# Adjacency loop of a graph-network kernel: VectorE's instructions of a round in another order

## The chip, the cores and the metric

The kernel runs on one core of a Trainium2 chip. The metric is the device time of one execution in microseconds (us). A core has five engines that run their own instruction streams side by side: TensorE (PE in the profile, its weight loads PEld), VectorE (DVE), ScalarE (ACT), GpSimd (POOL) and SyncE (SP), which issues most transfers here. They are ordered by semaphores alone: an instruction adds to one when it ends, and an engine waits until one has reached a value. That also holds for two instructions of the same engine: where the second reads what the first wrote, the program waits in between.

## The reference

Two graph networks run one after the other on 3125 nodes and 103125 edges, which are sorted by destination:

```
h = relu(layernorm(x));  x = x + GCN(h, src, dst)             # 4 layers, symmetric normalisation
h = relu(layernorm(x));  x = x + RGCN(h, src, dst, edge_type) # 3 layers, 16 relations, mean per relation
```

A GCN layer needs, for every destination node, the weighted sum of its sources' rows. The kernel turns the edge list into a dense matrix of edge counts once ("adjacency", held in `arena`), and the GCN layers then multiply with it. The loop that builds this matrix is what the change touches. It also computes, on the side, tables (`pull`, `slot_keys`) that the second network reads later.

## The kernel before

The program is a chain of stages with a barrier behind each: preparation, slots, relation counts, norm, adjacency (`build_adjacency`), GCN layers, relations. The adjacency stage takes the edges in 101 rounds of 8 tiles of 128 edges, in two groups (G = 2) of 4 tiles. Every engine runs its own loop over the rounds, two rounds per pass so that buffers alternate (`par`); the first two and the last three rounds stand outside the loop, which makes 98 rounds in it. The order within each engine is written out by hand. In one round r:

- VectorE, `keys(r + 2)`: copies the numbers of 8 tiles from `columns` into `stage` (L828), makes 8 one-hots of the destinations' keys, `oh_k` (L832, 128x500), and the one of 8 source one-hots that ScalarE does not make (L837, `oh_s`, 128x128).
- ScalarE, `sources(r + 2)`: the other 7 source one-hots from `stage` (L906, L910).
- TensorE, `turn(r + 1)`: two groups of 4 matmuls of `oh_s` with `oh_k` (L955), which give the edge counts of a window of 20 nodes.
- ScalarE, `take(r)`: copies the two groups' counts from PSUM to `counts` (L918).
- VectorE, `adds(r)`: adds them to the matrix at a place that depends on the data (L867, two additions; the places come from registers, loaded for two rounds at a time in the even one).
- VectorE, `slot_hots(r + 1)`: copies 4 tiles of slot numbers into `slot_stage` (L843) and makes 4 slot one-hots, `oh_slot` (L846, 128x896). There is one set of these.
- TensorE, `place(r + 1)`: 8 matmuls with them (L964). ScalarE, `take_placed`: copies the result to `valued` (L925, L926).
- VectorE, `ones(r)` (L853): a 0/1 table `put` from it, which SP stores to `pull`; TensorE's `slot_keys` (L973 to L979) and VectorE's (L858) read the slots' keys.

VectorE's waits: `s_st` and `s_s2` for its own copies, `s_ad` for its own last addition, `s_gm` for the placing, `s_mm` for the counting, `s_ct`, `s_gv` for ScalarE, `s_put` for the store, `s_key` and `s_src` for those who read `stage`.

In the trace, `h`, `work`, `lnbuf`, `rows`, `wts` and `csig` are the memories in which these buffers lie.

Of the kernel before, what the change touches and what calls it, by code (L numbers as in the profile page):

```python
# [6 lines left out]
ALU = mybir.AluOpType  # L7
# [3 lines left out]
P = 128  # L11
NODES, EDGES = 3125, 103125
BLOCKS = -(-NODES // P)
NPAD = BLOCKS * P
WIN = 20
RWIN = 19
TILES = -(-EDGES // P)
GT = 4
# [546 lines left out]
def zero_adjacency(e, p, b0, b1):  # L565

    return e.memset(p.arena[:, b0 * NPAD:b1 * NPAD].bitcast(F32), 0.0)
# [168 lines left out]
AT = 8  # L736
ASCAL = 7
# [33 lines left out]
def build_adjacency(p, t):  # L771
# [5 lines left out]
    G = AT // GT  # L777
    ROUNDS = EDGE_TILES // AT
    WIDE = BLOCKS * WIN
    d = p.d  # L780
    adj = p.arena[:, :].rearrange("p (b n) -> p b n", b=BLOCKS)
    p.live.append(p.saved)
    s_go, s_z, s_src, s_key, s_mm, s_ct, s_ad, s_st, s_df = (p.sem(n) for n in (
        "saves_landed", "zeroed", "sources", "keys", "outer", "counts", "added", "staged", "away"))
    s_s2, s_slot, s_gm, s_gv, s_cv, s_km, s_sk, s_put, s_out = (p.sem(n) for n in (
        "slots_staged", "slots", "placed", "placed_taken", "ones_kept", "slot_keys", "slot_keys_kept", "pull_stored",
        "keys_stored"))
# [3 lines left out]
    @block.sync  # L791
    def _(e):
        e.sem_inc(s_put, 16)
        with e.Fori(0, ROUNDS) as i:
            e.wait_ge(s_cv, i + 2)
            e.dma_start(d["pull"][bass.ds(i, 1)].rearrange("g p n -> p (g n)"), t.put).then_inc(s_put, 16)
        e.wait_ge(s_sk, ROUNDS + 2)
        e.dma_start(d["slot_keys"][:, :], t.keys_of_slots).then_inc(s_out, 16)
        e.wait_ge(s_put, 16 * ROUNDS + 16)
        e.wait_ge(s_out, 16)  # L800
# [7 lines left out]
    @block.vector  # L808
    def _(e):
        v = Tally(s_ad)  # L810
        v.inc(e.memset(t.ones_h, 1.0))
        e.wait_ge(s_go, 1)
        zero_adjacency(e, p, 5, NORM_TO).then_inc(s_z, 1)
        e.wait_ge(s_z, 2)
        for b in range(BLOCKS):
            v.inc(e.tensor_copy(adj[:, b, b * P:(b + 1) * P], p.ident[:, :]))
        e.wait_ge(s_ad, v.n)
        n0 = v.n
        regs = [e.alloc_register(f"adj_base{k}") for k in range(2 * G)]
        e.sem_inc(s_st)  # L820
        e.sem_inc(s_cv)
        e.sem_inc(s_sk, 2)

        def keys(r, par):

            e.wait_ge(s_key, r * NKEY + 1)
            e.wait_ge(s_src, r + 1)
            e.tensor_copy(t.stage[:, par, :, :], t.columns[:, :, bass.ds(r * AT, AT)]).then_inc(s_st, 1)  # L828
            e.wait_ge(s_st, r + 2)
            e.wait_ge(s_mm, r * G + 1)  # L830
            for k in range(AT):
                e.tensor_scalar(t.oh_k[par][:, k, :], t.iota_h[:, 0:WIDE], t.stage[:, par, 1, k:k + 1], None,  # L832
                                ALU.is_equal).then_inc(s_key, 1)
                if k >= ASCAL:
                    if not (isinstance(r, int) and r < 2):
                        e.wait_ge(s_gm, r)
                    e.tensor_scalar(t.oh_s[par][:, k, :], t.iota_h[:, 0:P], t.stage[:, par, 0, k:k + 1], None,  # L837
                                    ALU.is_equal).then_inc(s_key, 1)

        def slot_hots(r):  # L840

            e.wait_ge(s_gm, r + 1)
            e.tensor_copy(t.slot_stage, t.slot_key[:, :, bass.ds(r * GT, GT)]).then_inc(s_s2, 1)  # L843
            e.wait_ge(s_s2, r + 1)
            for k in range(GT):
                e.tensor_scalar(t.oh_slot[k], t.iota_h, t.slot_stage[:, 0, k:k + 1], t.slot_stage[:, 1, k:k + 1],  # L846
                                ALU.is_equal, ALU.mult).then_inc(s_slot, 1)

        def ones(r):

            e.wait_ge(s_gv, r * 2 + 2)
            e.wait_ge(s_put, r * 16 + 16)
            e.tensor_scalar(t.put, t.valued, 0.0, None, ALU.is_gt).then_inc(s_cv, 1)  # L853

        def slot_keys(r, par):

            e.wait_ge(s_km, r + 2)
            e.tensor_scalar(t.keys_of_slots[:, bass.ds(r * SLOT_TILES, SLOT_TILES)],  # L858
                            p.psum[:, 5 + 2 * par, KEY_AT:KEY_AT + SLOT_TILES], -1.0, None, ALU.add).then_inc(s_sk, 1)

        def adds(r, par, before):

            for g in range(G):
                base = e.snap(regs[par * G + g], min_val=0, max_val=NODES - 1)
                e.wait_ge(s_ct, r * G + g + 2 * G + 1)
                at = adj[:, :, bass.ds(base, WIN)]
                e.tensor_tensor(at, t.counts[par * G + g].rearrange("p (b w) -> p b w", b=BLOCKS), at, ALU.add).then_inc(s_ad, 1)  # L867
                e.wait_ge(s_ad, before + g + 1)

        e.sem_inc(s_key)  # L870
        keys(0, 0)
        slot_hots(0)
        keys(1, 1)
        with e.Fori(0, (ROUNDS - 3) // 2) as i:
            for par in range(2):
                r = i * 2 + par
                keys(r + 2, par)
                if par == 0:
                    e.load(regs, t.gbase[0:1, bass.ds(i * 2 * G, 2 * G)])
                adds(r, par, r * G + n0)  # L880
                slot_hots(r + 1)
                ones(r)
                slot_keys(r, par)
        for r in range(ROUNDS - 3, ROUNDS):
            if r % 2 == 0:
                n = min(2 * G, GPAD - r * G)
                e.load(regs[0:n], t.gbase[0:1, r * G:r * G + n])
            if r + 2 < ROUNDS:
                keys(r + 2, r % 2)
            adds(r, r % 2, r * G + n0)  # L890
            if r + 1 < ROUNDS:
                slot_hots(r + 1)
            ones(r)
            slot_keys(r, r % 2)

    @block.scalar
    def _(e):
# [1740 lines left out]
```

## Time and profile before

| | |
|---|---|
| median of 3 runs | 3589.85 us (3589.71 to 3590.92) |
| the profiled execution, device time | 3591.14 us |
| its span in the trace | 3589.4 us |
| granted TensorE clock, mean of the span | 0.936 |
| busy share of the span: PE, DVE, ACT, POOL | 77%, 62%, 37%, 34% |
| the adjacency loop's stretch | about 222 to 879 us |

The span is from the first to the last instruction in the trace; the device time holds 1.7 us more around it. Busy times are sums of durations, and durations of neighbours can overlap by a little, so a share near 90% of a stretch can be a full engine.

### The profile page before, as it was taken

Reading aid. Unit: us, or ns where it says so; the run is one execution under the profiler, and the core shown is the slowest. Engines: PE = TensorE matmul, PEld = TensorE weight load, DVE = VectorE, ACT = ScalarE, POOL = GpSimd, SP = SyncE. Lnnn points to the kernel's source line nnn. Section 1 sums busy time; section 2 is a strip of 40 time slices with the busy share of each in tenths; the row PEclk is TensorE's granted clock in tenths of the full one; section 3 lists DMA queues with packets and bytes.
Section 4 is the critical chain, followed back from the end, with each engine's and each line's share of the span. In section 5 each row is a group of like instructions: output and inputs, shape, how many; then the busy total and the mean of one; then the engine's idle time right before and its main releaser. Section 6 shows DMA issues by size and latency. Waiting matters only on the chain.

```text
span 3589.4 us, 81047 instructions
## 1 busy us (share of the span) xinstructions
PE 2766.2 (77%) x24551; PEld 1811.8 (50%) x24552; DVE 2234.7 (62%) x7930; ACT 1325.7 (37%) x2936; POOL 1221.7 (34%) x1269
## 2 busy tenths in 40 slices
PE   3346666666889997688888887888888878888887
PEld 1323333333555666455555555555555655555555
DVE  6688888886645346356555654556556555655655
ACT  0147777775322220333333333333333233333332
POOL 2020000000000000355555554555555455555554
PEclk9569888888999998899999998999999989999999
DMA  0010000001111002644444444444444444444442
GB/s 24 19 57 36 36 36 36 36 36 57 45 30 52 14 26 82 180 118 121 118 123 117 119 111 117 118 123 117 120 122 117 116 123 116 119 121 118 120 122 79
DMA packets 240377, 313.35 MB, mean 87 GB/s; under 512 B 41585, under 2 KB 213724, under 8 KB 240268
## 3 DMA queue, kind: packets, MB, share of 16 engines
q1 hardware_dynamic: 199596, 225.59, 23.8%
q0 software_dynamic: 40672, 86.39, 8.5%
q8 instruction: 58, 0.95, 0.1%
q14 instruction: 51, 0.42, 0.0%
HBM read 268.23 MB, written 43.59 MB: 87 GB/s over the span
## 4 chain that ended last, share of the span: by engine, by line
PE 24%; DMA 13%; issue 10%; DVE 5%; another core or an unknown queue 4%; POOL 3%; ACT 1%; DVEq 0%; SPq 0%; POOLq 0%; ACTq 0%
DMA arena<-pair,arena 12%; PE psum L2264 7%; PE psum L2277 7%; PE psum L2288 4%; PE psum L2241 4%; POOL arena L2181 3%; DVE arena L2453 2%; DVE arena L2449 1%; PE psum L2254 1%; DVE arena L2459 1%; DVE arena L2489 0%; PE psum L2215 0%; PE psum L2222 0%; DMA arena<-in_gbase 0%
## 5 line engine op out<-in xcount | busy, mean ns | idle before, releaser
L2181 POOL DMA_INDIRECT arena<-pair,arena x1212 | 1163.4, 960 | 965.1 <-DMA h<-h 472.1
L2459 DVE SCALAR_TENSOR_TENSOR arena<-psum,arena,work 128x304 f32<-128x304 f32 x606 | 428.5, 708 | 729.2 <-DMA h<-h 612.5
L2395 ACT ACTIVATE arena<-psum 128x512 f16<-128x512 f32 x303 | 180.8, 597 | 1249.0 <-remote 993.9
L2277 PE MATMUL psum<-arena 128*128 128x304 f16 x3939 | 563.8, 294 | 6.2 <-issue 4.2
L2241 PE MATMUL psum<-arena 128*32 128x256 f16 x7272 | 401.5, 278 | 208.1 <-issue 195.0
L2453 DVE TENSOR_SCALAR arena<-arena 128x304 f16<-128x304 f16 x2121 | 482.3, 300 | 0.0
L2264 PE MATMUL psum<-arena 128*128 128x304 f16 x2424 | 373.4, 297 | 136.0 <-DMA arena<-pair,arena 109.4
L2277 PEld LDWEIGHTS psum<-arena 128*128 128x128 f16 x3939 | 361.2, 98 | 180.7 <-issue 64.7
L2288 PE MATMUL psum<-arena 128*128 128x152 f32 (+1 forms) x2496 | 377.5, 297 | 4.1 <-DVE arena L2459 3.6
L2241 PEld LDWEIGHTS psum<-arena 128*32 128x32 f16 x7272 | 168.2, 94 | 405.4 <-issue 386.1
L1225 PE MATMUL psum<-arena,h 128*128 128x512 f16 x1250 | 347.7, 384 | 19.5 <-DMA h<-h 19.5
L2392 ACT ACTIVATE arena<-psum 128x1024 f16<-128x1024 f32 x303 | 308.7, 1019 | 141.5 <-PE psum L2241 51.2
L2288 PEld LDWEIGHTS psum<-arena 128*128 128x128 f32 x2496 | 347.2, 194 | 16.1 <-DVE arena L2459 3.9
L2264 PEld LDWEIGHTS psum<-arena 128*128 128x128 f16 x2424 | 214.4, 98 | 266.6 <-issue 182.2
L1037 POOL DMA_DIRECT2D h<-h x9 | 8.3, 925 | 929.7 <-issue 668.0
L2449 DVE TENSOR_SCALAR arena<-arena 128x304 f16<-128x304 f16 x1212 | 280.6, 295 | 32.9 <-ACT arena L2352 19.0
L964 PE MATMUL psum<-h,work 128*128 128x512 f16 (+1 forms) x404 | 136.0, 426 | 204.6 <-DVE work L846 204.6
L1226 PE MATMUL psum<-arena,h 128*128 128x128 f16 x1250 | 275.9, 221 | 0.0
L906 ACT ACTIVATE work<-h 128x128 f16<-128x128 f16 x707 | 216.5, 395 | 0.1
L1225 PEld LDWEIGHTS psum<-arena,h 128*128 128x128 f16 x1250 | 123.5, 99 | 169.0 <-DMA h<-h 20.3
L2489 DVE TENSOR_TENSOR arena<-arena,psum 128x19 f32 x606 | 105.8, 175 | 104.8 <-PE psum L2288 16.6
L2398 ACT ACTIVATE arena<-psum 64x128 f16<-64x128 f32 x606 | 159.7, 263 | 7.4
(288 smaller groups left out, 3309.0 us busy)
## 6 DMA issues: line engine op xcount, KB each, us to landing
work<-inverse SPq DMA_DIRECT2D x606, 152.0 KB
arena<-pull SPq DMA_DIRECT2D x303, 224.0 KB
pull<-rows SPq DMA_DIRECT2D x101, 224.0 KB
arena<-pair,arena POOLq DMA_INDIRECT x1212
h<-work SPq DMA_DIRECT2D x8, 640.0 KB
h<-h POOLq DMA_DIRECT2D x8, 640.0 KB, 6.6
pair<-arena SPq DMA_DIRECT2D x12, 256.0 KB
x_pad<-arena SPq DMA_DIRECT2D x1, 1600.0 KB, 7.2
```

Of the source, the lines that this page charges most:

```text
L906: e.activation(t.away[:, k, :], t.iota_h[:, 0:P], ACT.Abs, bias=t.stage[:, par, 0, k:k + 1], scale=-1.0).then_inc(s_df, 1)
L1225: e.matmul(bank[:, at:at + 512], wt, adj[:, b, i * GN:i * GN + 512], start=a, stop=z)
L1226: m = e.matmul(bank[:, at + 512:at + GN], wt, adj[:, b, i * GN + 512:i * GN + GN], start=a, stop=z)
L2181: e.indirect_dma_start(out=t.msg[:, j, k].rearrange("p h f -> p (h f)"), out_offset=None, in_=d[f"pair_{l}"].rearrange("n h f -> n (h f)") ...
L2241: m = e.matmul(p.psum[CAP * (b % 4):CAP * (b % 4) + CAP, GATHER + c // 2, c % 2 * 2 * RF:(c % 2 + 1) * 2 * RF], t.pull[:, slot, b * CAP:(b ...
L2264: m = e.matmul(p.psum[:, 0, 0:KEYS], t.msg[:, j % TP, tile, half, :], t.oh[:, j % 2, tile, :], start=(tile == 0 and half == 0), stop=(tile ...
L2277: m = e.matmul(p.psum[:, 1, 0:KEYS], t.smsg[:, j % 2, tile, half, :], t.soh[:, j % 2, tile, :], start=(tile == 0 and half == 0), stop=(til ...
L2288: m = e.matmul(p.psum[:, OUT + h, 0:n], t.wr[:, r, :], t.agg[h][:, r, :, :].rearrange("p g w -> p (g w)")[:, 0:n], start=(r == 0), stop=(r ...
L2392: e.activation(t.smsg[:, q, 0:4].rearrange("p k h f -> p (k h f)"), p.psum[:, GATHER:GATHER + 2, :].rearrange("p b n -> p (b n)"), ACT.Cop ...
L2449: e.tensor_scalar(t.oh[:, j % 2, k, :], t.iota[:, 0:KEYS], t.keys[:, j * GT + k:j * GT + k + 1], None, ALU.is_equal).then_inc(s_oh, 1)
L2453: e.tensor_scalar(t.soh[:, j % 2, c, :], t.iota[:, 0:KEYS], t.skeys[:, at:at + 1], None, ALU.is_equal).then_inc(s_oh, 1)
L2459: e.scalar_tensor_tensor(t.agg[h % 2][:, :, k % BATCH, :], p.psum[:, k % 2, 0:KEYS].rearrange("p (r w) -> p r w", r=REL), t.back[:, l:l + ...
```

## The change

`keys` is cut into `staged` (the copy into `stage`), `keys` (the 8 key one-hots) and `last_sources` (the source one-hot); `slot_hots` into `slot_staged` (the copy into `slot_stage`) and `slot_hots`; `adds` into two calls of `add`. The calls of a round are then put in another order: the key one-hots, the first addition, the slot copy, the source one-hot, the second addition, the slot one-hots, the copy into `stage` for round r + 3, `ones`, `slot_keys`. The wait for the last addition stands in front of the next addition, and no longer behind each one; one such wait is added at the end of the stage. The source one-hot has no wait of its own for the placing now, since the slot copy in front of it has the same one. The bodies of the other engines are the same.

```diff
-        def keys(r, par):
+        def staged(r, par):
 
             e.wait_ge(s_key, r * NKEY + 1)
             e.wait_ge(s_src, r + 1)
             e.tensor_copy(t.stage[:, par, :, :], t.columns[:, :, bass.ds(r * AT, AT)]).then_inc(s_st, 1)
+
+        def keys(r, par):
+
             e.wait_ge(s_st, r + 2)
             e.wait_ge(s_mm, r * G + 1)
             for k in range(AT):
                 e.tensor_scalar(t.oh_k[par][:, k, :], t.iota_h[:, 0:WIDE], t.stage[:, par, 1, k:k + 1], None,
                                 ALU.is_equal).then_inc(s_key, 1)
-                if k >= ASCAL:
-                    if not (isinstance(r, int) and r < 2):
-                        e.wait_ge(s_gm, r)
-                    e.tensor_scalar(t.oh_s[par][:, k, :], t.iota_h[:, 0:P], t.stage[:, par, 0, k:k + 1], None,
-                                    ALU.is_equal).then_inc(s_key, 1)
-
-        def slot_hots(r):
+
+        def last_sources(r, par):
+
+            for k in range(ASCAL, AT):
+                e.tensor_scalar(t.oh_s[par][:, k, :], t.iota_h[:, 0:P], t.stage[:, par, 0, k:k + 1], None,
+                                ALU.is_equal).then_inc(s_key, 1)
+
+        def slot_staged(r):
 
             e.wait_ge(s_gm, r + 1)
             e.tensor_copy(t.slot_stage, t.slot_key[:, :, bass.ds(r * GT, GT)]).then_inc(s_s2, 1)
+
+        def slot_hots(r):
+
             e.wait_ge(s_s2, r + 1)
...
-        def adds(r, par, before):
-
-            for g in range(G):
-                base = e.snap(regs[par * G + g], min_val=0, max_val=NODES - 1)
-                e.wait_ge(s_ct, r * G + g + 2 * G + 1)
-                at = adj[:, :, bass.ds(base, WIN)]
-                e.tensor_tensor(at, t.counts[par * G + g].rearrange("p (b w) -> p b w", b=BLOCKS), at, ALU.add).then_inc(s_ad, 1)
-                e.wait_ge(s_ad, before + g + 1)
+        def add(r, par, g):
+
+            base = e.snap(regs[par * G + g], min_val=0, max_val=NODES - 1)
+            e.wait_ge(s_ct, r * G + g + 2 * G + 1)
+            e.wait_ge(s_ad, r * G + g + n0)
+            at = adj[:, :, bass.ds(base, WIN)]
+            e.tensor_tensor(at, t.counts[par * G + g].rearrange("p (b w) -> p b w", b=BLOCKS), at, ALU.add).then_inc(s_ad, 1)
...
         with e.Fori(0, (ROUNDS - 3) // 2) as i:
             for par in range(2):
                 r = i * 2 + par
                 keys(r + 2, par)
                 if par == 0:
                     e.load(regs, t.gbase[0:1, bass.ds(i * 2 * G, 2 * G)])
-                adds(r, par, r * G + n0)
+                add(r, par, 0)
+                slot_staged(r + 1)
+                last_sources(r + 2, par)
+                add(r, par, 1)
                 slot_hots(r + 1)
+                staged(r + 3, 1 - par)
                 ones(r)
                 slot_keys(r, par)
```

The first two and the last three rounds are put in the same order.

```order
L828 COPY h<-h 128x16
L829 REGISTER_ALU
L830 ISA
L832 TENSOR_SCALAR h<-h 128x500 x8
L837 TENSOR_SCALAR work<-h 128x128
L879 ISA
L879 TENSOR_LOAD work
L864 ISA
L867 ISA
L867 TENSOR_TENSOR arena<-h,arena 128x25x20
```

The same engine and round in the changed kernel, from the key one-hots (L835 there) to the source one-hot (L841), with the first addition (L874) and the slot copy (L847) between them:

```order
L835 TENSOR_SCALAR h<-h 128x500 x8
L891 ISA
L891 TENSOR_LOAD work
L870 ISA
L872 REGISTER_ALU
L874 ISA
L874 TENSOR_TENSOR arena<-h,arena 128x25x20
L847 ISA
L847 COPY lnbuf<-h 128x8
L841 TENSOR_SCALAR work<-h 128x128
```

The source one-hot has gone from in front of the first addition to behind it, and the copy into `stage` no longer stands in front of the key one-hots.

VectorE before, from the second addition of that round to `slot_keys`:

```order
L867 TENSOR_TENSOR arena<-h,arena 128x25x20
L868 REGISTER_ALU
L843 ISA
L843 COPY lnbuf<-h 128x8
L846 TENSOR_SCALAR h<-h,lnbuf 128x896 x2
L846 TENSOR_SCALAR work<-h,lnbuf 128x896 x2
L851 REGISTER_ALU
L852 ISA
L853 TENSOR_SCALAR rows<-wts 128x896
L858 ISA
L858 TENSOR_SCALAR h<-psum 128x7
```

The same place in the changed kernel (slot one-hots L853, copy into `stage` L828, `ones` L860, `slot_keys` L865):

```order
L874 TENSOR_TENSOR arena<-h,arena 128x25x20
L853 TENSOR_SCALAR h<-h,lnbuf 128x896 x2
L853 TENSOR_SCALAR work<-h,lnbuf 128x896 x2
L826 ISA
L828 ISA
L828 COPY h<-h 128x16
L858 REGISTER_ALU
L859 ISA
L860 TENSOR_SCALAR rows<-wts 128x896
L865 ISA
L865 TENSOR_SCALAR h<-psum 128x7
```

The slot copy has left the place between the second addition and the slot one-hots, and the copy into `stage` stands between these and `ones`.

## Rows read from the trace of the kernel before

**Rows 1.** Stretch; busy us (count) of PE, PEld, DVE, ACT, POOL; clock, DMA, GB/s:

```profile
240.00:860.00 620.00, 422.29 (x2882) 203.46 (x2881) 538.96 (x1825) 479.97 (x1154) 0.00 (x0) 0.88 0.10 36
```

**Rows 2.** Copies of L828 there: ns min/median/max, first and last start:

```profile
L828 DVE COPY h<-h x96: 161/166/170, 244.0 to 857.7; 128x16 f32 x96
```

**Rows 3.** VectorE, one round: start, duration, instruction [idle before, releaser]:

```profile
507.75 0.17 DVE L828 COPY h<-h 128x16 f32 x1
508.05 2.16 DVE L832 TENSOR_SCALAR work<-h 128x500 f16<-128x500 f16 x8
510.12 0.25 DVE L837 TENSOR_SCALAR work<-h 128x128 f16<-128x128 f16 x1
510.29 0.50 DVE L867 TENSOR_TENSOR arena<-work,arena 128x500 f16 x1
511.02 0.50 DVE L867 TENSOR_TENSOR arena<-work,arena 128x500 f16 x1 [0.23 <-DVE arena L867]
511.69 0.17 DVE L843 CAST lnbuf<-h 128x8 f32 x1 [0.16 <-DVE arena L867]
511.89 0.94 DVE L846 TENSOR_SCALAR h<-h,lnbuf 128x896 f16<-128x896 f16 x2
...
513.59 0.39 DVE L853 TENSOR_SCALAR rows<-wts 128x896 f16<-128x896 f16 x1
513.89 0.16 DVE L858 TENSOR_SCALAR h<-psum 128x7 f32 x1
513.96 0.17 DVE L828 COPY h<-h 128x16 f32 x1
```

**Rows 4.** Waits from 240 to 860 us: total us, times, longest:

```profile
PE psum L964 <- DVE work L846: 197.7, 96, 2.6
...
DVE arena L867 <- DVE arena L867: 22.6, 96, 0.2
DVE work L837 <- PE psum L964: 15.3, 32, 0.6
```

**Rows 5.** Busy time and granted clock of two single rounds, columns as in Rows 1:

```profile
243.80:249.90 6.10, 6.07 (x16) 2.40 (x17) 4.47 (x17) 3.45 (x10) 0.00 (x0) 0.50 0.10 38
251.30:257.40 6.10, 3.68 (x30) 1.91 (x30) 5.54 (x20) 5.16 (x14) 0.00 (x0) 1.00 0.10 38
```

**Rows 6.** TensorE, columns as in Rows 3: both clocks, the exception, the last:

```profile
243.83 1.03 PE L964 MATMUL psum<-h,work 128*128 128x512 f16 x2 [2.55 <-DVE work L846]
...
249.99 0.29 PE L973 MATMUL psum<-csig,wts 128*128 128x1 f16 x6
...
251.30 0.60 PE L964 MATMUL psum<-h,work 128*128 128x512 f16 x2 [0.85 <-DVE work L846]
...
254.52 0.29 PE L973 MATMUL psum<-csig,wts 128*128 128x1 f16 x6
...
625.34 1.03 PE L964 MATMUL psum<-h,work 128*128 128x512 f16 x2 [1.78 <-DVE work L846]
...
863.59 0.60 PE L964 MATMUL psum<-h,work 128*128 128x512 f16 x2 [2.42 <-DVE work L846]
```

**Rows 7.** VectorE's first addition of an even round behind a waiting source one-hot:

```profile
247.75 0.51 DVE L867 TENSOR_TENSOR arena<-h,arena 128x500 f16 x1 [0.46 <-issue]
```

**Rows 8.** VectorE in the unrolled rounds, second addition and slot copy:

```profile
867.02 0.45 DVE L867 TENSOR_TENSOR arena<-h,arena 128x500 f16 x1 [0.22 <-DVE arena L867]
867.51 0.17 DVE L843 CAST lnbuf<-h 128x8 f32<-128x8 f16 x1
```

**Rows 9.** ScalarE from one copy of placed slots to the next:

```profile
866.44 0.60 ACT L925 ACTIVATE wts<-psum 128x512 f16<-128x512 f32 x1 [1.85 <-PE psum L964]
...
871.61 0.60 ACT L925 ACTIVATE wts<-psum 128x512 f16<-128x512 f32 x1
```

**Rows 10.** VectorE's last two `ones`:

```profile
874.68 0.39 DVE L853 TENSOR_SCALAR rows<-wts 128x896 f16<-128x896 f16 x1
...
877.95 0.40 DVE L853 TENSOR_SCALAR rows<-wts 128x896 f16<-128x896 f16 x1 [1.84 <-ACT wts L926]
```

More of the change, by code:

```diff
@@ L859, in slot_keys @@
                             p.psum[:, 5 + 2 * par, KEY_AT:KEY_AT + SLOT_TILES], -1.0, None, ALU.add).then_inc(s_sk, 1)
-        def adds(r, par, before):
-            for g in range(G):
-                base = e.snap(regs[par * G + g], min_val=0, max_val=NODES - 1)
-                e.wait_ge(s_ct, r * G + g + 2 * G + 1)
-                at = adj[:, :, bass.ds(base, WIN)]
-                e.tensor_tensor(at, t.counts[par * G + g].rearrange("p (b w) -> p b w", b=BLOCKS), at, ALU.add).then_inc(s_ad, 1)
-                e.wait_ge(s_ad, before + g + 1)
+        def add(r, par, g):
[4 more added lines that the diff above has]
+            e.tensor_tensor(at, t.counts[par * G + g].rearrange("p (b w) -> p b w", b=BLOCKS), at, ALU.add).then_inc(s_ad, 1)
         e.sem_inc(s_key)
+        staged(0, 0)
+        slot_staged(0)
         keys(0, 0)
+        last_sources(0, 0)
         slot_hots(0)
+        staged(1, 1)
         keys(1, 1)
+        last_sources(1, 1)
+        staged(2, 0)
         with e.Fori(0, (ROUNDS - 3) // 2) as i:
@@ L884, in _ @@
         for r in range(ROUNDS - 3, ROUNDS):
-            if r % 2 == 0:
+            par = r % 2
+            if r + 2 < ROUNDS:
+                keys(r + 2, par)
+            if par == 0:
                 n = min(2 * G, GPAD - r * G)
                 e.load(regs[0:n], t.gbase[0:1, r * G:r * G + n])
+            add(r, par, 0)
+            if r + 1 < ROUNDS:
+                slot_staged(r + 1)
             if r + 2 < ROUNDS:
-                keys(r + 2, r % 2)
-            adds(r, r % 2, r * G + n0)
+                last_sources(r + 2, par)
+            add(r, par, 1)
             if r + 1 < ROUNDS:
                 slot_hots(r + 1)
+            if r + 3 < ROUNDS:
+                staged(r + 3, 1 - par)
             ones(r)
-            slot_keys(r, r % 2)
+            slot_keys(r, par)
+        e.wait_ge(s_ad, ROUNDS * G + n0)
     @block.scalar
```

## Prediction, made before the changed kernel ran

> **What bounds the kernel now.** Only the adjacency loop is touched, so I read its stretch alone. The table of windows first [rows 1]: over 620 us VectorE is the busiest engine, and none is full (539 us VectorE, 480 ScalarE, 422 TensorE). Then the program's beat: the copy into `stage` at L828 comes 96 times between 244.0 and 857.7 us [rows 2], 613.7 / 95 = 6.46 us a round, and the loop has 98 rounds. Then one round of VectorE in order of time [rows 3]. Read it by the distances between starts. Where an instruction reads nothing of the one in front of it, it starts before that one has ended: L858 follows L853 after 0.30 us although L853 lasts 0.39, L867 follows L837 after 0.17 (0.25 long), and L828 follows L858 after 0.07 (0.16 long). Where it waits for the one in front, it starts after that one's end: L832 0.30 behind the copy (0.17 long), the second addition 0.73 behind the first (0.50 long), L843 0.67 behind the second (0.50 long), L846 0.20 behind L843 (0.17 long). The handover between the additions stands 96 times [rows 4]. So VectorE is the chain that sets the round, and these four handovers lie on it.
>
> TensorE adds to it from outside. It waits for the slot one-hots in all 96 rounds, 197.7 us [rows 4], and in 43 of 99 rounds its matmuls for placing and counting took over 3.6 us instead of 3.2. The granted clock of such a round was 0.50 (1.2 GHz), of a quiet one 1.00 (2.4 GHz) [rows 5]. Before the slow ones TensorE had been idle for 2.55 us (the first) to 2.42 (the last) [rows 6]; idles under 2.2 us were followed by 40 quiet rounds and one slow one, behind 1.78 us [rows 6], idles over 2.2 us by 42 slow and 16 quiet ones. Slow rounds lasted 6.86 us on average, quiet ones 6.11. In a slow round the placing ends late, VectorE waits for it in front of L837 (32 times, 15.3 us [rows 4]), and behind that wait the register load of the even rounds is bare: 0.46 us "issue" [rows 7].
>
> **The change, part by part.** No instruction is added or removed but register arithmetic; ScalarE, TensorE and SP issue what they did, and no DMA moves. The terms are those of the round in [rows 3], 6.21 us long.
> 1. The copy for the round after next now stands behind the slot one-hots, with `ones` and `slot_keys` between it and its readers. It costs its own slot, 0.07 (nearest row: L858 in front of it, as short, and 0.07 to the next). Its readers come 0.07 + 0.30 + 0.07 = 0.44 later, more than the 0.30 that the handover took. L832 saves 0.30 - 0.07 = 0.23.
> 2. Between the additions now stand the slot copy and the last source one-hot. By slots: the first addition 0.50 - 0.08 (the overlap seen behind L853 and L837) = 0.42, the copy 0.07, the one-hot 0.17, in all 0.66. By the handover: 0.50 plus the 0.16 seen behind an addition at L843, also 0.66. So 0.66 for 0.73, and both instructions vanish from where they stood: the one-hot's 0.17 in front of the first addition, and the copy's handover below.
> 3. The second addition had 0.67 + 0.20 = 0.87 to the slot one-hots; now only its slot, 0.42.
> The new round: eight key one-hots 2.07, 0.66, 0.42, four slot one-hots 1.70, copy 0.07, `ones` 0.30, `slot_keys` 0.07: 5.29 for 6.21, a saving of 0.92. The additions are longer here than usual; the average quiet round of 6.11 becomes 5.19, call it 5.20.
>
> The unshown spacings have two ends. If each addition and copy overlapped nothing, but cost its length and 0.04 (L843 behind an addition in the unrolled rounds, 867.51 against 867.02 + 0.45 [rows 8]), the additions would be 0.54 + 0.21 + 0.29 = 1.04 apart, 0.54 would follow, and the copy would take 0.21: 0.38 + 0.12 + 0.14 = 0.64 more, a round of 5.84. At the other end VectorE stops mattering and ScalarE sets the round. I take the slots as seen, because three pairs in [rows 3] overlap and none without a wait does not.
>
> What is late next: ScalarE. From one L925 to the next, with no wait shown in front of the second, it took 871.61 - 866.44 = 5.17 us [rows 9]. That is just under 5.20, so it follows VectorE with hardly any slack; if that row still holds a short wait, its own round is shorter, and at the least some 5.0. TensorE needs 3.22 for its matmuls at 2.4 GHz (251.30 to 254.52 [rows 6]) and some 0.46 for the slot keys. In a round of 5.20 its idle shrinks from some 2.4 to about 1.5 us, under every idle that came before a slow round. So I expect the clock to stay at 2.4 GHz and the 0.35 us by which 6.46 exceeds 6.11 to go too. The wait for the placed slots also moves behind the first addition, 0.4 us later, and under it only one copy, one one-hot and one addition queue.
>
> Two covers were looked at. The store of `put` must land before the next `ones`: in the last rounds two of them stood 3.27 us apart and the second waited for ScalarE, not for the store [rows 10], so 5.20 leaves room. The additions of a round need ScalarE's counts: these are copied in front of L925. The waits of before show no addition waiting for them [rows 4]; with 5.17 against 5.20 ScalarE just keeps up, and if it does not, VectorE waits for it and the round becomes ScalarE's.
>
> **The sum.** 98 rounds x (6.46 - 5.20) = 123.5 us; nothing is counted for the rounds outside the loop. The profiled execution took 3591.1 us (span 3589.4), so 3467.6; the median of the runs is 1.3 lower, and I say 3467. A measurement of this kernel tells some 0.2% (7 us) from no change.
>
> **A rule against it.** The Trainium skill, VectorE: DVE Perf Modes, section "The DRAIN you can't avoid", says that after each operation the next one does not start until the pipe has emptied, and that leaving out semaphores between chained operations saves nothing. By it the change would gain nothing here. The trace does not agree for these instructions, see the overlap of 0.09 behind L853 [rows 3].
>
> **Rivals.**
> A (0.74): as above, a round of 5.0 to 5.35: 3448 to 3482.
> B (0.10): the clock still falls in 43 of 99 rounds. Each costs 6.86 - 6.11 = 0.75, or 0.33 a round: 5.53, 98 x 0.93 = 91, 3500. For it: one fall behind only 1.78 us; against it: 40 quiet rounds behind short idles.
> C (0.05): the register load of every even round is bare, since it now stands directly in front of the first addition: 0.46 [rows 7] in 49 rounds, 23 us of the gain lost, 3490. Against: eight one-hots of 2.07 us lie in front of it, and in quiet rounds it shows nothing.
> D (0.05): the spacings at the costly end, 5.84: 98 x 0.62 = 61, 3530.
> E (0.03): nothing is won, since an instruction costs the same with or without a wait in front of it; then the round stays 6.46 and the time 3590.
> F (0.03), slower: TensorE stays at 1.2 GHz and becomes the bound. Placing and counting take 249.99 - 243.83 = 6.16 at that clock [rows 6], with the slot keys 6.62, with a handover 6.7: 98 x 0.24 = 24 us slower, 3615. It decides only if over five rounds in six are slow ((6.46 - 5.20) / (6.7 - 5.20) = 0.84).
>
> The range 3448 to 3505 holds A, B and C and leaves D, E and F out, about 1 in 10; I keep it since A's low end is ScalarE's bound and its high end meets C's. Faster is A to D, 0.94; the same is E, 0.03; slower F, 0.03.
>
> **What would show it.** The copy at L828 should come every 5.2 us or so; the addition's second start 0.58 to 0.68 behind its first, with the slot copy and the one-hot between them; slot one-hots 0.35 to 0.42 behind the second addition; no wait at the slot copy; granted clock of the stretch near 1.00 against 0.88 [rows 1]; TensorE's idle near 1.5 us a round; ScalarE's wait in front of L925 nearly gone. I am wrong if VectorE waits for ScalarE in front of the additions in most rounds, if slow rounds persist, or if the distance from one instruction to an unrelated one is its full length.

## Result: 3.6% faster, and the profile after

| | before | changed |
|---|---|---|
| median of 8 runs | 3590.63 us (3583.82 to 3592.13) | 3459.27 us (3455.52 to 3464.42) |
| ratio of the times | | 0.9637, 95% interval 0.9626 to 0.9647 |
| profiled execution, its span | 3591.14, 3589.4 | 3457.37, 3455.6 |
| forecast | | 3467 (3448 to 3505) |

The span fell by 133.8 us. The stage's last transfer (the store of `slot_keys`) starts at 749.5 us instead of 879.1, so 129.6 of them are in the touched loop and around it; the remaining 4 lie in later stages whose code is the same, and are no more than the runs differ among themselves.

The loop's stretch in the trace of the changed kernel, columns as in [rows 1]:

```profile
240.00:740.00 500.00, 357.15 (x2910) 185.46 (x2910) 500.00 (x1844) 483.71 (x1168) 0.00 (x0) 1.00 0.12 45
```

and the copies of L828 in it, as in [rows 2]:

```profile
L828 DVE COPY h<-h x98: 154/169/191, 235.4 to 735.4; 128x16 f32 x98
```

The round is 500.0 / 97 = 5.15 us, where it was 6.46. VectorE is busy 500.00 of 500.00 us (539 of 620 before), and TensorE's granted clock is 1.00 (2.4 GHz) instead of 0.88. One round of VectorE, to be held against [rows 3]; here L835 are the key one-hots, L874 the additions, L847 the slot copy, L841 the source one-hot, L853 the slot one-hots, L860 `ones`, L865 `slot_keys`:

```profile
503.61 0.17 DVE L828 COPY h<-h 128x16 f32 x1
503.69 0.39 DVE L860 TENSOR_SCALAR rows<-wts 128x896 f16<-128x896 f16 x1
503.99 0.16 DVE L865 TENSOR_SCALAR h<-psum 128x7 f32 x1
504.07 2.16 DVE L835 TENSOR_SCALAR work<-h 128x500 f16<-128x500 f16 x8
506.13 0.50 DVE L874 TENSOR_TENSOR arena<-work,arena 128x500 f16 x1
506.51 0.16 DVE L847 CAST lnbuf<-h 128x8 f32 x1
506.57 0.25 DVE L841 TENSOR_SCALAR work<-h 128x128 f16<-128x128 f16 x1
506.77 0.52 DVE L874 TENSOR_TENSOR arena<-work,arena 128x500 f16 x1
507.16 0.92 DVE L853 TENSOR_SCALAR h<-h,lnbuf 128x896 f16<-128x896 f16 x2
507.99 0.93 DVE L853 TENSOR_SCALAR work<-h,lnbuf 128x896 f16<-128x896 f16 x2
508.84 0.17 DVE L828 COPY h<-h 128x16 f32 x1
```

No row has an idle time in brackets. Every instruction starts before the one in front of it has ended: the copy costs 0.08, the additions start 0.64 apart (0.73 before), the slot one-hots follow the second after 0.39 (0.87 before). The waits from 240 to 740 us, against [rows 4]:

```profile
PE psum L989 <- DVE work L853: 142.4, 97, 1.6
PEld psum L998 <- ACT wts L951: 8.9, 48, 0.3
ACT wts L950 <- issue: 0.6, 4, 0.2
```

VectorE is not among those who wait. TensorE waits for the slot one-hots 1.47 us a round (142.4 / 97; it was 197.7 / 96 = 2.06), never more than about 1.6, and ScalarE's waits for the placing are gone. Before, from 240 to 860 us, they were:

```profile
ACT wts L925 <- PE psum L964: 127.1, 90, 2.6
```

Two of TensorE's longest idles, beside [rows 6]:

```profile
503.83 0.60 PE L989 MATMUL psum<-h,work 128*128 128x512 f16 x2 [1.54 <-DVE work L853]
...
509.06 0.60 PE L989 MATMUL psum<-h,work 128*128 128x512 f16 x2 [1.55 <-DVE work L853]
```

### The profile page after: what moved, and what is told of

Same layout as the page of the kernel before. It is cut to its first block, busy times and chain, and to the rows that moved or that the text cites. A ratio compares the mean times of both kernels' runs of the same rounds, so it can differ in the third digit from the quotient of the medians.

```text
span 3455.6 us, 80954 instructions
## 1 busy us (share of the span) xinstructions
PE 2686.4 (78%) x24551; PEld 1781.4 (52%) x24552; DVE 2191.6 (63%) x7930; ACT 1322.5 (38%) x2936; POOL 1221.6 (35%) x1269
## 4 chain that ended last, share of the span: by engine, by line
PE 27%; DMA 12%; issue 11%; DVE 4%; POOL 4%; another core or an unknown queue 3%; ACT 1%; DVEq 0%; SPq 0%; POOLq 0%; ACTq 0%
DMA arena<-pair,arena 12%; PE psum L2289 8%; PE psum L2302 7%; PE psum L2313 5%; PE psum L2266 5%; POOL arena L2206 4%; DVE arena L2478 1%; PE psum L2279 1%; DVE arena L2474 1%; DVE arena L2484 1%; PE psum L2240 1%; DVE arena L2514 0%; PE psum L2247 0%; PE psum L2365 0%
## 5 line engine op out<-in xcount | busy, mean ns | idle before, releaser
L2266 PE MATMUL psum<-arena 128*32 128x256 f16 x7272 | 394.4, 278 | 190.4 <-issue 174.0
L989 PE MATMUL psum<-h,work 128*128 128x512 f16 (+1 forms) x404 | 110.8, 356 | 145.6 <-DVE work L853 145.6
```

Of the source, the lines that this page charges most:

```text
L2266: m = e.matmul(p.psum[CAP * (b % 4):CAP * (b % 4) + CAP, GATHER + c // 2, c % 2 * 2 * RF:(c % 2 + 1) * 2 * RF], t.pull[:, slot, b * CAP:(b ...
```

## Experiments

The theory: each wait of VectorE for its own last result costs time because nothing stands in between, and TensorE's longer idle costs its clock on top. The rivals: only the wait for the placing and the clock pay; or only the order pays and the semaphore waits are free; or ScalarE, not VectorE, sets the new round. These runs were on three chips where the kernel before takes 3555 to 3561 us instead of 3590, so each time is held against the kernel before on the same chip, and rounds are compared in the trace. In each, the round is the distance from the first to the last of the rows shown, divided by their number less one.

**The copy into `stage` alone moved ahead** (in the kernel before):

```diff
                 slot_hots(r + 1)
+                staged(r + 3, 1 - par)
                 ones(r)
                 slot_keys(r, par)
```

> The kernel before, with only the copy into stage moved behind the slot one-hots of the round ahead. Theory (each handover on VectorE is paid, the clock follows TensorE's idle): the copy's handover goes, 0.23 us a round, so at least 98 x 0.23 = 23 us less, 3568; TensorE's idle in quiet rounds falls from 2.45 to about 2.2 us, where slow rounds begin, so some of the 34 us that the low clock costs may go as well, down to 3534. Rival (only the wait for the placed slots and the clock pay, VectorE's handovers are hidden): 3590, unchanged.

Measured: 3538.6 against 3561.0, ratio 0.9939 (0.9919 to 0.9959), 22 us less. L828 in the trace of this run:

```profile
L828 DVE COPY h<-h x98: 164/168/171, 237.2 to 845.0; 128x16 f32 x98
```

607.8 / 97 = 6.27 us a round, 0.19 less; in the rounds with TensorE at 2.4 GHz 5.90 for 6.13. The clock stayed at 0.88, and the slow rounds that remained took 6.77 (6.86 before), which is why the average gained less. So where the clock is high this handover was paid in full, alone, and the rival by which VectorE's handovers are hidden is out.

**The copy put back** (in the changed kernel):

```diff
+                staged(r + 2, par)
                 keys(r + 2, par)
...
                 slot_hots(r + 1)
-                staged(r + 3, 1 - par)
                 ones(r)
```

> The changed kernel with the copy into stage put back directly in front of the key one-hots. Theory: that handover returns alone, 0.23 us a round, 5.39 instead of 5.16: 3459 + 22 = 3481, and the granted clock of the loop stays at 1.00, since TensorE's idle is about 1.7 us. Rival (ScalarE is the bound of the changed loop, so VectorE has room): 3459 to 3465.

Measured: 3469.0 against 3561.0, ratio 0.9746 (0.9727 to 0.9765). The round is 0.37 longer than the changed kernel's, not 0.23, and the granted clock is 0.91, not 1.00; the expectation of the clock missed. L828, the stretch, and TensorE ahead of a round at low clock:

```profile
L828 DVE COPY h<-h x98: 156/166/179, 235.9 to 772.2; 128x16 f32 x97, 128x16 f32<-128x16 f32 x1
```

```profile
240.00:740.00 500.00, 379.38 (x2703) 182.12 (x2704) 479.55 (x1717) 447.12 (x1085) 0.00 (x0) 0.91 0.11 41
```

```profile
296.27 0.81 PE L987 MATMUL psum<-h,work 128*128 128x512 f16 x2 [1.66 <-DVE work L853]
296.87 1.06 PE L987 MATMUL psum<-work 128*128 128x512 f16 x2
```

Two 512-column matmuls take 1.06 here and 0.59 at the high clock: the clock fell behind an idle of only 1.66 us. Whether this explains the other 0.14 was asked next.

**The same, with TensorE kept busy:** 12 short matmuls a round fill part of its idle; nothing reads them.

```diff
+        def filler(par):
+            for k in range(12):
+                e.matmul(p.psum[:, 4 + 2 * (1 - par), 0:104], t.iota_h[:, 0:P], t.iota_h[:, 0:104], start=True, stop=True)
...
                 slot_keys(r, par)
+                filler(par)
                 place(r + 1, 1 - par)
```

> The changed kernel with the copy into stage back in front of the key one-hots (its own run took 5.53 us a round, 0.37 more than the changed kernel, where the handover alone is 0.23, and TensorE's clock fell again behind idles from 1.66 us), and with 12 short matmuls (128 x 104) a round in TensorE's idle, whose results nothing reads. Theory (the excess of 0.14 a round is the low clock): granted clock 1.00, no slow round, 5.39 a round, some 14 us less than without the matmuls. Rival (the copy's place costs more than its handover): 5.53 stays, with the clock at 1.00.

Measured: 3450.8 against 3555.4, ratio 0.9692 (0.9668 to 0.9716): more work and 0.5% less time than without it. The clock is 1.00 and the round (710.5 - 241.6) / 87 = 5.39:

```profile
L865 DVE TENSOR_SCALAR h<-psum x88: 150/161/178, 241.6 to 710.5; 128x7 f32 x88
```

So the copy's place costs its handover, 5.39 - 5.15 = 0.24, and the rest was the clock.

**The kernel before with TensorE kept busy:** 24 such matmuls in the same place, VectorE as it was.

```diff
                 slot_keys(r, par)
+                filler(par)
                 place(r + 1, 1 - par)
```

> The kernel before, with 24 short matmuls (128 x 104) a round between the slot keys and the placing, into a PSUM bank that the placing overwrites; they fill about 1.3 us of TensorE's idle and nothing reads them. Theory: the granted clock of the loop rises from 0.88 to near 1.00, slow rounds go, the round falls from 6.46 to about 6.11: 98 x 0.35 = 34 us less, 3556, with VectorE's four handovers as they were. Rival (the clock is a consequence and costs nothing, or the fillers hold up the placing): 3590 or more.

Measured: 3529.1 against 3561.0, ratio 0.9908 (0.9890 to 0.9927), 32 us less. The clock is 1.00, no round is slow:

```profile
240.00:740.00 500.00, 397.99 (x4412) 247.46 (x4411) 452.57 (x1549) 408.44 (x981) 0.00 (x0) 1.00 0.10 37
```

```profile
L828 DVE COPY h<-h x98: 160/164/171, 236.7 to 831.4; 128x16 f32 x97, 128x16 f32<-128x16 f32 x1
```

594.7 / 97 = 6.13 us a round. The added matmuls, and the idle that is left behind them:

```profile
503.51 1.27 PE L984 MATMUL psum<-h 128*128 128x104 f16 x24
506.07 0.60 PE L964 MATMUL psum<-h,work 128*128 128x512 f16 x2 [1.29 <-DVE work L846]
```

The low clock cost the kernel before 6.46 - 6.13 = 0.33 us a round; the remaining 0.98 to 5.15 are VectorE's own.

**The new order, but each wait behind its writer** (in the changed kernel):

```diff
             e.tensor_copy(t.stage[:, par, :, :], t.columns[:, :, bass.ds(r * AT, AT)]).then_inc(s_st, 1)
+            e.wait_ge(s_st, r + 2)
...
-            e.wait_ge(s_st, r + 2)
...
             e.tensor_copy(t.slot_stage, t.slot_key[:, :, bass.ds(r * GT, GT)]).then_inc(s_s2, 1)
+            e.wait_ge(s_s2, r + 1)
...
-            e.wait_ge(s_s2, r + 1)
...
-            e.wait_ge(s_ad, r * G + g + n0)
...
+            e.wait_ge(s_ad, r * G + g + n0 + 1)
```

> The changed kernel's order of instructions, but each of the four waits right behind the instruction that it waits for (the copy into stage, the first addition, the slot copy, the second addition). Theory (what pays is that work stands between writer and wait): 0.07 becomes 0.30 behind the copy, 0.35 becomes 0.60 behind each addition, 0.07 becomes 0.21 behind the slot copy, in all 0.87 a round: 6.03, 3459 + 85 = 3544, and with an idle of TensorE around 2.3 us the low clock may come back, up to 3575. Rival (the order pays, since the wait for the placed slots has moved behind the first addition and the clock stays up; the semaphore waits cost nothing): 3459 to 3470.

Measured: 3531.6 against 3561.0, ratio 0.9917 (0.9899 to 0.9935); a round of 601.4 / 97 = 6.20, where 6.03 was expected. VectorE in it:

```profile
L828 DVE COPY h<-h x98: 164/168/172, 236.7 to 838.1; 128x16 f32 x98
```

```profile
502.70 0.17 DVE L828 COPY h<-h 128x16 f32 x1
503.09 0.39 DVE L860 TENSOR_SCALAR rows<-wts 128x896 f16<-128x896 f16 x1 [0.22 <-DVE h L828]
503.40 0.16 DVE L865 TENSOR_SCALAR h<-psum 128x7 f32 x1
503.68 2.17 DVE L835 TENSOR_SCALAR h<-h 128x500 f16<-128x500 f16 x8
```

The instructions are those of the changed kernel in the same order; only the places of the waits differ, and that is 1.05 us a round. `ones` starts 0.39 behind the copy instead of 0.08, although it does not read it. The 0.17 over the forecast lies behind `slot_keys`, where the key one-hots start after 0.28 in this round and 0.19 on average instead of 0.08, and in the 0.39, for which I had put 0.30; behind the second addition it was less than forecast, 0.49 for 0.60. One thing I had not looked for: the clock was 0.88 again, but slow rounds took 6.23 and quiet ones 6.18. In this order, with the slot copy behind the first addition, and in a round of this length low clock costs almost nothing; in the order before, in a round about as long, it cost 0.75 a slow round.

**One source one-hot from ScalarE to VectorE** (in the changed kernel):

```diff
-ASCAL = 7
+ASCAL = 6
```

> The changed kernel with 6 instead of 7 source one-hots made by ScalarE and two instead of one by VectorE. Theory (VectorE alone sets the round): VectorE gets 0.17 more, 5.15 becomes 5.32, some 16 us more, unless TensorE's longer idle (1.47 becomes 1.64) brings back slow rounds, then a little more. Rival (ScalarE sets the round, VectorE fills up to it): ScalarE loses 0.31 and a part of L935's 1.04, the round stays at 5.15 or falls to 5.0.

Measured: 3447.1 against 3555.4, ratio 0.9685 (0.9661 to 0.9710); the round (714.5 - 241.2) / 89 = 5.32, with 6 slow rounds of 97 behind idles from 1.67 us:

```profile
L865 DVE TENSOR_SCALAR h<-psum x90: 145/151/207, 241.2 to 714.5; 128x7 f32 x90
```

VectorE got 0.17 more and the round grew by 0.17. VectorE sets it.

**One short activation more on ScalarE** (in the changed kernel; its result is not used):

```diff
+            e.activation(t.scratch96, t.iota_h[:, 0:96], ACT.Abs, bias=t.stage[:, par, 0, 0:1], scale=-1.0)
             for k in range(ASCAL):
```

> The changed kernel with one more activation a round on ScalarE (128 x 96, its result is read by nobody), some 0.30 us. Theory (ScalarE follows VectorE with under 0.1 us to spare): ScalarE becomes the bound, the round is 5.15 + 0.30 less that slack, 5.35 to 5.45, and VectorE waits in front of its additions. Rival (ScalarE has room): 5.15 stays.

Measured: 3442.6 against 3555.4, ratio 0.9675 (0.9651 to 0.9699); the round (710.6 - 241.8) / 89 = 5.27. ScalarE shows what the activation costs, from its start to the next:

```profile
L866 DVE TENSOR_SCALAR h<-psum x90: 154/160/170, 241.8 to 710.6; 128x7 f32 x90
```

```profile
503.08 0.39 ACT L931 ACTIVATE work<-h 128x96 f16<-128x96 f16 x1
503.34 2.15 ACT L933 ACTIVATE work<-h 128x128 f16<-128x128 f16 x7
```

0.26 were added and the round grew by 0.12. VectorE now waits in front of the first addition, which starts on average 0.37 behind the last key one-hot instead of 0.26. So ScalarE has 0.14 us to spare in the changed kernel and needs 5.27 - 0.26 = 5.01 a round itself. The round came out a little under the expected 5.35 to 5.45.

**`ones` on GpSimd** (in the changed kernel):

```diff
+        with e.Fori(0, ROUNDS) as r:
+            held(e, s_gv, r * 2 + 2, passed)
+            held(e, s_put, r * 16 + 16, passed)
+            e.tensor_scalar(t.put, t.valued, 0.0, None, ALU.is_gt).then_inc(s_cv, 1)
...
-                ones(r)
```

> The changed kernel with the operation for ones (128 x 896, SBUF to SBUF) on GpSimd, which is idle in this loop. VectorE loses 0.30 a round. Theory: VectorE would need 4.85, but ScalarE, just behind, sets 5.03 to 5.15, so at most 12 us less than the changed kernel, 0 at the least. Rival (GpSimd and VectorE get in each other's way): VectorE's own instructions grow longer, or the operation on GpSimd takes longer than a round, and the round grows beyond 5.15.

Measured: 3564.9 against 3555.4, ratio 1.0022 (1.0009 to 1.0034): the whole gain is lost, and the rival holds. The round is 633.2 / 97 = 6.53 us:

```profile
L832 DVE COPY h<-h x98: 155/161/165, 236.1 to 869.3; 128x16 f32 x98
```

GpSimd, and VectorE at the same time:

```profile
500.67 2.56 POOL L811 TENSOR_SCALAR rows<-wts 128x896 f16<-128x896 f16 x1 [2.59 <-ACT wts L947]
```

```profile
500.85 1.54 DVE L857 TENSOR_SCALAR h<-h,lnbuf 128x896 f16<-128x896 f16 x2
502.31 1.59 DVE L857 TENSOR_SCALAR work<-h,lnbuf 128x896 f16<-128x896 f16 x2
503.81 0.16 DVE L832 COPY h<-h 128x16 f32 x1
```

Two slot one-hots take 1.46 us beside it instead of 0.84, and all four 2.96 instead of 1.68: in this round VectorE gave up 0.30 and lost 1.28. TensorE's idle grew, from 1.55 us at the longest to over 2.5 in more than half of the rounds, and its clock fell to 0.87; how much of the loss is the clock's was not taken apart.

**Both copies on GpSimd**, a round ahead, and the eighth key one-hot between the additions; the changed kernel ran again beside it:

```diff
+        def copies(r, par):
+            if not (isinstance(r, int) and r < 2):
+                held(e, s_key, (r - 1) * NKEY + 1, passed)
+                held(e, s_src, r + 1, passed)
+            e.tensor_copy(t.stage[:, par, :, :], t.columns[:, :, bass.ds(r * AT, AT)]).then_inc(s_st, 1)
+            if not (isinstance(r, int) and r < 2):
+                held(e, s_slot, (r - 1) * GT, passed)
+            e.tensor_copy(t.slot_stage[par], t.slot_key[:, :, bass.ds(r * GT, GT)]).then_inc(s_s2, 1)
...
                 add(r, par, 0)
-                slot_staged(r + 1)
                 last_sources(r + 2, par)
                 add(r, par, 1)
-                slot_hots(r + 1)
-                staged(r + 3, 1 - par)
+                slot_hots(r + 1, 1 - par)
```

> The changed kernel itself, on the same chip as the run beside it, as its yardstick: a round of 5.15 us and a ratio to the kernel before near 0.964, whatever the chip's own level.

> The changed kernel with both copies on GpSimd (slot_stage twice, so that they run a round ahead), and the eighth key one-hot between the additions in place of the slot copy. VectorE loses 0.15 us a round. Theory: 5.15 becomes 5.00, where ScalarE (5.27 less the added 0.29, so about 4.98) nearly sets the round too; up to 15 us less than the changed kernel, and TensorE's clock stays at 1.00, since its idle shrinks to 1.3 us. Rival (GpSimd at work slows VectorE, as the larger operation did): VectorE's instructions beside the copies grow longer and the round stays at 5.15 or goes above it.

Measured: 3416.7 (3415.9 to 3418.2) against 3436.1 (3432.4 to 3437.6) for the changed kernel on the same chip; the ratios to the kernel before are 0.9591 (0.9571 to 0.9612) and 0.9647 (0.9623 to 0.9671). `slot_keys` in the two traces, this one first:

```profile
L879 DVE TENSOR_SCALAR h<-psum x95: 146/156/171, 244.1 to 714.7; 128x7 f32 x95
```

```profile
L865 DVE TENSOR_SCALAR h<-psum x92: 146/160/170, 241.5 to 710.4; 128x7 f32 x92
```

470.6 / 94 = 5.01 and 468.9 / 91 = 5.15 us a round. GpSimd's copies, whose count and mean stand here:

```profile
L812 POOL COPY h<-h 128x16 f32 x92 | 56.6, 615 | 111.3 <-DVE h L843 56.0 <-DVE work L843 55.3
L815 POOL CAST lnbuf<-h 128x8 f32 x92 | 17.8, 194 | 275.6 <-DVE work L867 275.6
```

VectorE's instructions are not longer beside these small ones. With 5.01 VectorE is busy throughout, and the round is as long as what ScalarE needs. This version beats both kernels, by 144 and 19 us on that chip.

## Why the forecast held, and where its terms were off

- **VectorE's chain of handovers sets the round: right.** With TensorE's clock out of the way the round before is 6.13, and the changed one 5.15: 0.98, forecast 0.92. The copy's term (0.23) measured 0.23 and 0.24 in the experiments on it, at high clock.
- **The additions' terms were mis-sized.** I took a slot of 0.42 for an addition and 0.66 between the two. In the trace an addition lasts 0.45 on average, not the 0.50 of [rows 3], and gives way after 0.35, so the overlap is 0.10, not 0.08. The two start 0.35 + 0.07 + 0.17 = 0.59 apart on average: the wait that is left between them is hidden by the slots but for 0.01. Terms 2 and 3 together gave 0.98 - 0.24 = 0.74 for 0.69.
- **The low clock's share: right in size for the kernel before** (0.33 measured, 0.35 forecast), and right that it goes. But I took an idle of 1.5 us for short enough without asking by how much, and the margin was small: the longest idle of the changed kernel is 1.55 us, and once the copy was put back the clock fell behind idles from 1.66. That the margin sufficed was in part luck. The forecast had one row that warned, the fall behind 1.78 us, and gave it to a rival.
- **Rival B's price was not settled.** A slow round was to cost 0.75 as before. With the waits put back it cost 0.05 (6.23 against 6.18): in a round about as long as before, the new order takes a slow round nearly for nothing. That fits the slot copy's waiting 0.4 us later, a term I named and did not count, but no run shows that wait's share alone. With the copy put back, in the same order and a shorter round, the 0.14 on average fell on 27 slow rounds of 96, some 0.5 for each. So in a round near 5.2 a low clock would probably have cost much again.
- **ScalarE next in line: right in kind.** It needs 5.01, not the 5.17 of [rows 9], which held a short wait: the second L925 there starts 1.09 behind the L918 in front of it, and 0.94 in the run with one activation more.
- **Rivals C and D** did not come up. For the register load of C, no row of the changed loop shows VectorE idle. The spacings of D are 0.35 behind an addition and 0.07 behind a copy, not 0.54 and 0.21.
- **Rival E, and the rule that stood against it.** The Trainium skill, VectorE: DVE Perf Modes, section "The DRAIN you can't avoid", says that a semaphore between chained operations costs nothing. Here the same instructions in the same order took 1.05 us a round more with four waits moved behind their writers. The measurement decides: that statement does not hold for this loop. The section also says that a next operation that is not held starts earlier, which the forecast left out; the trace agrees, 0.35 behind an addition of 0.45.
- **Rival F** did not come up; the clock is 1.00. The Trainium skill, TensorE: Matmul & The Clock Gate, section "HAM oscillation — how this bites in real kernels", describes matmul bursts with waits between them that each start at half clock. The kernel before agrees in part: in 43 of 99 rounds its matmuls ran at 1.2 GHz for a stretch. With matmuls put into the waits none did, and 0.88 and 0.91 became 1.00.
- The sum: 98 x (6.46 - 5.15) = 128 us in the loop, 123.5 forecast; 129.6 by the stage's end; 131 to 134 by medians and spans.

## What to carry to other kernels

On an engine that is full in sum, read the distances between starts, not the durations: an instruction that need not wait starts before the one in front has ended, and one that waits starts behind its end, by 0.04 us where nothing else stands between the two (slot copy and slot one-hots) and by 0.13 to 0.23 where register arithmetic does [rows 3]. So put independent work between writer and reader, and the wait in front of the reader, not behind the writer. And look at what a change does to TensorE's idle: here a handover of 0.24 us cost 0.14 more by the clock, and a few unused matmuls tell how much of a time is the clock's.

## What the runs showed of the hardware

- In these loops, from 243 us on, TensorE's clock stayed at 2.4 GHz behind every idle up to 1.65 us and fell to 1.2 GHz behind some, not all, of those from 1.66 us up (27 of 96 rounds with the copy put back, 43 of 99 in the kernel before). Filler matmuls of 1.27 us in the gap brought the stretch from 0.88 to 1.00.
- A wait in the middle of the stream also lays bare the register arithmetic behind it. With the waits put back, the copy ended at 502.87 us, two register instructions ran from 502.91 to 503.04, and `ones`, which does not read the copy, began at 503.09; the last one in front of the key one-hots ended at 503.63, and these began at 503.68, 0.28 us behind `slot_keys` instead of 0.08.
- A GpSimd operation on 128 x 896 elements took 2.56 us, and VectorE's one-hots beside it started 0.73 us apart instead of 0.42, while a GpSimd copy of 128 x 16 took 0.6 us on average and lengthened nothing of VectorE's that the trace shows.
